# Layer 0's value products over four key tiles, moved into one slot of the TensorE schedule

### What does this kernel compute?

```python
# layer 0: adaptive norm, a bias of 512 x 512 for each of the 16 heads and a key mask
x = _ln(src) * (1.0 + scale) + shift
q, k, v = heads(x @ Wq + bq), heads(x @ Wk + bk), heads(x @ Wv + bv)
scores = jnp.einsum('bhqd,bhkd->bhqk', q / math.sqrt(HEAD_DIM), k) + attention_bias
scores = jnp.where(src_mask, -jnp.inf, scores)
ctx = jnp.einsum('bhqk,bhkd->bhqd', jax.nn.softmax(scores, axis=-1), v)
x = x + (merged(ctx) @ Wo + bo)
x = x + _gelu2((_ln(x) * g2 + beta2) @ W1 + b1) @ W2 + b2
# layer 1: the same without bias and scale, causal instead of masked, exact gelu, and a gate
return x + g * (x2 - x)
```

### Which lines change?

The value product's four key tiles are issued in one call, in slot 2 of each part and behind the transpose of that slot, where before they stood in slots 1 to 4, ahead of the transpose. The last part's product, in the phase behind, stands in slot 1 instead of slots 0 to 3. The pieces of the second feed-forward product are no longer given to the slots of an X phase in which values stand; their places are now whole slots, by `second_slot`, on TensorE and on VectorE, which reads the sums.

```diff
+VALUES_AT = 2
+def second_slot(at, start, n, per):
+
+    kind = next(key[0] for key in PLANS if PLANS[key] is at)
+    room = [s for s in range(start, start + 40) if kind != "X" or s >= STEPS or s % (2 * G) != VALUES_AT]
+    return room[int(n / per)]
...
-            def values0(b, part_no, kt):
+            def values0(b, part_no):
                 g, half = divmod(part_no, 2)
-                if kt == 0:
-                    pe.wait_ge(e_done, e_no(0, b, 2 * G * (part_no + 1)))
-                    if part_no == 0:
-                        wait_emptied(pe, 0, b, "V", 1)
-                    if half == 0:
-                        pe.wait_ge(raw_ready, group_no(0, b, g))
-                for j in range(G):
-                    at = VW * (g * G + j)
-                    mm = pe.matmul(psC[j * QW:(j + 1) * QW, half * S // 2:(half + 1) * S // 2], vx[0][:, kt, at:at + QW],
-                                   prob0[:, part_no % 2, j, kt, :], start=kt == 0, stop=kt == T - 1)
-                mm.then_inc(pv_done, 1)
+                pe.wait_ge(e_done, e_no(0, b, 2 * G * (part_no + 1)))
+                if part_no == 0:
+                    wait_emptied(pe, 0, b, "V", 1)
+                if half == 0:
+                    pe.wait_ge(raw_ready, group_no(0, b, g))
+                for kt in range(T):
+                    for j in range(G):
+                        at = VW * (g * G + j)
+                        mm = pe.matmul(psC[j * QW:(j + 1) * QW, half * S // 2:(half + 1) * S // 2], vx[0][:, kt, at:at + QW],
+                                       prob0[:, part_no % 2, j, kt, :], start=kt == 0, stop=kt == T - 1)
+                    mm.then_inc(pv_done, 1)
...
-                    for kt in range(T):
-                        yield kt
-                        values0(b, 2 * NG - 1, kt)
+                    yield 1
+                    values0(b, 2 * NG - 1)
...
                 for t in range(T):
                     for f in range(FC):
-                        yield f2[t // 2] + (t % 2 * FC + f) / per
+                        yield second_slot(at, f2[t // 2], t % 2 * FC + f, per)
                         outer(l, b, t, f)
...
                 for s in range(STEPS):
                     if s + AHEAD < STEPS:
                         scores0(b + 1, s + AHEAD)
+                    turn(b + 1, s)
                     part_no = s // (2 * G) - 1
-                    if part_no >= 0 and 1 <= s % (2 * G) <= T:
-                        values0(b + 1, part_no, s % (2 * G) - 1)
-                    turn(b + 1, s)
+                    if part_no >= 0 and s % (2 * G) == VALUES_AT:
+                        values0(b + 1, part_no)
...
                 for i in range(2):
-                    yield f2[i] + 2 * FC / per + 1
+                    yield second_slot(at, f2[i], 2 * FC - 1, per) + 1
```

More of the change, by code:

```diff
@@ L1027, in second_norm, with feed_forward @@
                 transposed(*at.tail, "T2")
-            def feed_forward(which, f1, step, f2, per):
+            def feed_forward(at, which, f1, step, f2, per):
                 if not which:
@@ L1058, in streams @@
             def streams(at):
-                return [Stream(tail(at)), Stream(second_norm(at)), Stream(feed_forward(at.ffn, at.f1, at.step, at.f2, at.per)),
-                        Stream(feed_forward(at.early, at.g1, at.g_step, at.g2, at.g_per)), Stream(projections(at))]
+                return [Stream(tail(at)), Stream(second_norm(at)), Stream(feed_forward(at, at.ffn, at.f1, at.step, at.f2, at.per)),
+                        Stream(feed_forward(at, at.early, at.g1, at.g_step, at.g2, at.g_per)), Stream(projections(at))]
             def phase_x(b, dense):
```

### What did one profiled run look like?

One profiled execution on the slowest core, in us unless ns is written; L12 is line 12 of the kernel. 1 busy time (PEld: TensorE's weight loads), 2 busy tenths in 40 slices (PEclk: granted clock), 3 DMA queues, 4 the chain that ended last, 5 costly groups with the idle time before them and its releaser, 6 DMA issues.

```text
span 1015.6 us, 14648 instructions
## 1 busy us (share of the span) xinstructions
PE 850.3 (84%) x4830; PEld 475.2 (47%) x4830; DVE 608.1 (60%) x1693; ACT 499.2 (49%) x879; POOL 416.7 (41%) x422
## 2 busy tenths in 40 slices
PE   3678989899767869898998877899999897699778
PEld 1344446456433425465544433455546463446245
DVE  5899886766657805646847834566846654636021
ACT  1166886666503456466732455566742435054421
POOL 3846577854102239386402229385601113012320
PEclk8789999999976888999998997999999999899779
DMA  8466797345530034356641045355421114100000
GB/s 249 121 218 203 233 297 202 118 125 143 167 85 2 1 89 141 94 180 195 194 117 43 2 116 138 102 175 184 146 76 43 42 43 139 48 2 2 22 1 21
DMA packets 84155, 114.70 MB, mean 113 GB/s; under 512 B 9801, under 2 KB 49517, under 8 KB 84081
## 3 DMA queue, kind: packets, MB, share of 16 engines
q1 hardware_dynamic: 84080, 113.77, 37.7%
HBM read 86.28 MB, written 2.10 MB: 87 GB/s over the span
## 4 chain that ended last, share of the span: by engine, by line
PE 64%; DVE 18%; issue 8%; ACT 6%; POOL 3%; SPq 1%; DMA 0%; DVEq 0%; ACTq 0%; POOLq 0%
PE psD L897 11%; PE psD L909 10%; PE psE L929 8%; PE psC L942 5%; PE psC L973 5%; PE psD L869 4%; PE psS L921 4%; PE psD L885 3%; DVE tiles L1333 3%; PE psS L951 3%; PE psE L961 3%; PE psD L876 2%; ACT prob L682 2%; DVE junk L1348 2%; PE psD L855 1%
## 5 line engine op out<-in xcount | busy, mean ns | idle before, releaser
L546 POOL TENSOR_TENSOR tiles<-tiles,mask_neg 128x512 f32<-128x512 f32 x240 | 281.7, 1201 | 94.3 <-DMA tiles<-in_fside_Bx16xSxS 77.5
L1333 DVE CUSTOM_DVE_ANT_0 tiles<-psS,tiles 128x512 f32<-128x512 f32 x256 | 174.3, 688 | 144.9 <-PE psS L921 111.0
L670 ACT ACTIVATE prob<-psE 128x512 f32<-128x512 f32 x256 | 151.6, 595 | 115.9 <-PE psE L929 107.3
L1348 DVE CUSTOM_DVE_ANT_0 junk<-psS,later 128x128 bf16<-128x128 f32 (+3 forms) x256 | 121.1, 489 | 124.8 <-PE psS L951 124.0
L661 ACT ACTIVATE tiles<-tiles,rmax 128x512 f32<-128x512 f32 x224 | 161.2, 720 | 59.7 <-DVE rmax L1333 58.9
L929 PE MATMUL psE<-ident,tiles 128*128 128x128 f32 x1024 | 165.5, 286 | 4.2 <-ACT prob L670 3.7
L929 PEld LDWEIGHTS psE<-ident,tiles 128*128 128x128 f32 x1024 | 120.9, 144 | 83.1 <-issue 36.5
L682 ACT ACTIVATE prob<-psE 128x512 f32<-128x512 f32 (+1 forms) x192 | 95.9, 526 | 118.9 <-PE psE L961 117.5
L897 PE MATMUL psD<-hT,w 128*128 128x512 f32 x256 | 131.9, 627 | 17.0 <-DVE work L1274 13.3
L585 POOL TENSOR_SCALAR_AFFINE_SELECT prob<-prob 128x256 f32<-128x256 f32 x128 | 52.7, 436 | 220.9 <-ACT prob L682 220.9
L909 PE MATMUL psD<-w,work 128*128 128x256 f32 x512 | 135.4, 386 | 5.4 <-ACT hT L713 4.8
(11 more groups left out here) (112 smaller groups left out, 942.1 us busy)
## 6 DMA issues: line engine op xcount, KB each, us to landing
tiles<-in_fside_Bx16xSxS SPq DMA_DIRECT2D x256, 256.0 KB, 2.8
q<-work SPq DMA_DIRECT2D x96, 128.0 KB, 2.6
k<-work SPq DMA_DIRECT2D x96, 128.0 KB, 2.4
w<-in_L_cond_W SPq DMA_DIRECT2D x12, 1024.0 KB, 5.9
res<-in_x SPq DMA_DIRECT2D x4, 512.0 KB, 6.8
out<-x SPq DMA_DIRECT2D x4, 512.0 KB, 5.0
mask_u<-in_mask_Bx1xSxS_bk SPq DMA_DIRECT2D x4, 256.0 KB, 3.1
q<-mT SPq DMA_DIRECT2D x48, 4.0 KB, 1.7
```

The costliest lines, as they stand in the source:

```text
L546: pool.tensor_tensor(tile(b, s), tile(b, s), mask_neg[:, tile_of(s)[1], :], ALU.add).then_inc(masked_p, 1)
L670: act.activation(prob0[:, part_no % 2, j, :, s % 2 * P:(s % 2 + 1) * P], psE[:, e_no(0, b, s) % 2, :].rearrange("p (k q) -> p k q", k=T), ...
L1333: dve.tensor_tensor_reduce(tile(b, s), psS[:, n % 2, :], tile(b, s), 1.0, -3e38, ALU.add, ALU.max, rmax[0][:, s:s + 1]).then_inc(s_drained, 1)
L1348: dve.tensor_tensor_reduce(junk[:, n % 2, 0:w], psS[:, n % 2, 0:w], later[:, S - w:S], 1.0, -3e38, ALU.add, ALU.max, rmax[1][:, h * T + t: ...
```

### What were the times without the change?

| | before |
|---|---|
| median of 3 runs | 1013.95 us (1010.61 to 1018.62) |
| profiled execution, time | 1017.46 us |
| profiled execution, span | 1015.6 us |
| TensorE matmul busy | 850.3 us (84%) |
| TensorE weight load busy | 475.2 us (47%) |
| VectorE busy | 608.1 us (60%) |
| ScalarE busy | 499.2 us (49%) |
| GpSimd busy | 416.7 us (41%) |
| mean granted TensorE clock | 0.919 |

### What was expected?

TensorE was taken to set the pace, with slack on ScalarE, VectorE and the bias loads. Of 28 us TensorE time saved, 16 us would reach the end: from about 1014 us to 998 us, between 988 and 1009.

### Did it help?

Faster: a run takes 1.1% less time than it did.

The changed kernel takes 1001.27 us (median of 4 runs, 1000.26 to 1004.48) beside 1016.29 us for the kernel before (four runs, the three of the table above and one more): ratio 0.989, 95% interval 0.984 to 0.994. A second set of runs gave 1002.67 us and 0.9878 (0.984 to 0.992).

A forecast was written before the change was run, and what follows sets the result against it.

The forecast's parts named there:

- The main cause: Layer 0's value products on TensorE: an isolated key tile costs 0.72 us, four 2.88 us; run together, a part takes 2.0 us.
- The size of the saving: Layer 0's value products: 0.9 us saved for each part, 28 us of TensorE time over 8 parts in four batches.
- about half would reach the end: Of 28 us TensorE time saved, the chain count gave a third, 10 us; the forecast took a little over half, 16 us.
- The way in which I said that it could fail: The 2 us burst keeps scores from VectorE, transposes from ScalarE; both, and the gating, hold TensorE up; time about 1014 us.
- a small help to ScalarE: Value products moved behind the transpose let ScalarE have its tile first; no size given.
- The step of the second product over the value slot: Second product's pieces skip the value slot: removes no work, only keeps that slot from growing past 3 us.

### Why was the prediction right in the time, and where its account was too smooth?

I forecast 998 us (988 to 1009) for a kernel of 1014; it took 1001 to 1003 us, a ratio of 0.989 (0.984 to 0.994) in one set of runs and 0.988 (0.984 to 0.992) in another.

**The main cause was right: adjacent key tiles.** Layer 0's value product uses 32 of TensorE's 128 columns for each matmul, and each run of such narrow matmuls between full-width ones costs extra time. In a stretch with a full clock, one part of eight slots took 11.99 us with one run of narrow matmuls, 12.33 us with two and 12.99 us with four: 0.33 us for each run. In the whole, with four key tiles adjacent the kernel took 1003 us and TensorE was busy 822 us; with one key tile to a slot, in the new order behind the transpose, 1017 and 844 us; with all four in the one slot but a full-width transpose between them, 1017 and 846 us. The last of these also delays one exponential in eight by some 2 us, so that its whole loss is the lost adjacency is not shown; the one before it has no such side effect. Against the cause as a simple sum stands one run: two slots with two adjacent key tiles each took 1014 us, where two of three savings should have made 1006 us. The Trainium skill, page "TensorEngine Tiling (Array Packing)", section "Key Properties", says that changing the tiling mode drains TensorE. The trace agrees in so far as each run has a price; the drain itself is not seen in it, and the 0.33 us is this case's figure, which the page does not give.

**The size of the saving was right.** I took an isolated key tile at 0.72 us, so 2.88 us for four, and a whole part at 2.0 us. A part measured 1.96 to 2.07 us: 1.87 us from its start to the next instruction, 0.09 us on the transposes ahead, and up to 0.11 us on what stands behind. I forecast 28 us less TensorE time; it was busy 26 us less in one profile (850.3 to 824.2) and 29 us less in the other.

**That about half would reach the end was right as a number, by luck in part, and wrong as a picture.** I set the value products' 51 us of the chain that ended last against 256 x 0.57 = 146 us that they were to take in all, a third. The count was wrong by two: four batches of eight parts of four key tiles are 128 key tiles, 73 us. The right share is 0.7, which would have given 20 us and a forecast of 994 us. The 16 us that I then took, a little over half, came from neither count; 13 to 15 us came. And I spread the share over all phases alike, where it differs between them. The last two of the four X phases gave 11 of the 13 us: 132.8 to 127.0 us and 132.8 to 127.5 us. The first 376 us, with the first two X phases, gave nothing: those phases went from 99.2 to 102.6 us and from 133.1 to 135.4 us, and the third began at 376.9 instead of 376.2 us. (Single profiles of the first phase differ by some 4 us for the same instructions, and the second took 132.5 us in a kernel that has the change but for the step of the second product; that they got longer is not shown, only that they gave nothing.) With four adjacent key tiles in the last two X phases only, and 14 of 32 parts put back, the kernel took 998.7 us, no longer than with all of them (ratio 0.984, 0.979 to 0.990).

**The way in which I said that it could fail did happen, in the first two X phases.** I had named it as the way to no gain: the 2 us block without scores or transposes holds VectorE and ScalarE up, and they then hold TensorE up. TensorE's idle time grew from 14.8 to 19.6 us in the first X phase and from 14.3 to 19.6 us in the second, and by about 4 us in each in the kernel without the step. In the second profile of the changed kernel it waited 6.4 us instead of 2.1 for ScalarE's exponentials in the first phase; in the second 4.7 instead of 2.6 us for VectorE's row maxima and 3.7 instead of 1.1 us for the gating, VectorE's read of a first feed-forward piece that frees its buffer. The second phase also had two stretches of 4 to 5 us at the lower clock level where the kernel before had none but at its end, some 3 us more by my estimate.

**I missed what the order does to a wait in the late phases.** Near their start TensorE waited 1.78 us for VectorE's gating, and the granted clock behind it was 0.56 for 3.85 us, mostly the 1.2 GHz level. The value products now stand in that wait. In the third X phase 0.18 us of it is left and the clock stays at 2.4 GHz, so the four tiles around it take 10.6 us instead of 14.3. Of the 3.7 us, 2.2 us come with the order alone (12.1 us with one key tile to a slot behind the transpose), and over the whole late phases the order and the step gave 2.7 and 2.9 us of the 5.8 and 5.3 us. So about half of the late phases' gain is not adjacency. But the same order lengthened the second X phase by 4.0 us (the first by 2.6 us, within what its profiles differ by), and as a whole it came to nothing: with the order and the step alone the kernel measured 1.001 (0.998 to 1.003) of before. I had counted it as a small help to ScalarE; no help is seen.

**The step of the second product over the value slot is worth nothing, as I said.** Without it the kernel took 1003.2 us, ratio 0.988, the same as with it.

**What stays open.** Two key tiles to a slot, in two slots, gave 0.999 (0.996 to 1.002): its late phases were 3.9 and 5.4 us shorter, but its second X phase was 5.2 us longer and its last phase 2.4 us. By span times granted clock it saved 5.9 us at full rate where four adjacent key tiles saved 11.5, and a clock of 0.920 instead of 0.923 took most of it back; the clock of single runs differs by more, so this is an estimate. What decides where the clock falls in the early phases was not found. Which of ScalarE and VectorE would have to be relieved there was not tried.

### What carries over to other kernels?

Count the changes between narrow and full-width matmuls on TensorE, and price one from neighbouring rows of the trace with and without it (here 0.33 us): adjacent narrow matmuls save that much of TensorE's time, and whether the kernel gets it is another question. So ask for each phase, and not for the whole span, whether TensorE is the engine that the others wait for; where it isn't, small pieces spread over the slots are fillers, and gathering them only turns work into waits. Where TensorE must wait in its own queue, put the gathered block into the wait.

### What did the runs show of the hardware?

In the kernel before, the same wait in the two late X phases, 1.78 us and 1.75 us, was followed by the lower clock level; a wait of 1.20 us at that place, with one key tile to a slot behind the transpose, was not, and neither was one of 1.59 us some 10 us later in the kernel before, where a first-product piece took 1.12 us as usual. The length of the wait alone does not decide it. Two profiles of the changed kernel differ behind the same waits of the second X phase: behind 1.91 us the granted clock was 1.00 in the first profile and behind 1.93 us 0.58 in the second (the same matmuls took 1.98 and 3.30 us), while behind 1.51 us, some 25 us earlier, it was 0.52 in the first and 1.00 in the second.

Behind the 1.78 us the loss was about as large as the wait: 3.85 us at a granted clock of 0.56 is 3.85 x (1 - 0.56) = 1.7 us of full-rate time. In it a value group took 1.08 us instead of 0.64, and a first-product piece 1.83 us instead of 1.12.
